# Second phase of a fused state-space and mixture-of-experts kernel: other distances between its steps, more buffers and uneven last groups

**Trace summary.** The page is one execution under the profiler, slowest core; times in us unless marked ns, Lnnn a source line. Parts: engine busy times, 40 slices in busy tenths (PEclk is TensorE's granted clock), DMA queues, the critical chain, the costliest instruction groups (busy, mean ns, idle before and its releaser), DMA issues.

```text
span 199.7 us, 3998 instructions
## 1 busy us (share of the span) xinstructions
PE 150.0 (75%) x896; PEld 134.8 (68%) x896; DVE 125.6 (63%) x529; ACT 113.8 (57%) x373; POOL 108.4 (54%) x133
## 2 busy tenths in 40 slices
PE   3579999999999999432203999999999999980000
PEld 3579999999999999422203788888888888840000
DVE  4840566898988988769650037758666966775000
ACT  2301568687888887914420354677786777763300
POOL 4403000525888787887872000476867687678850
PEclk9999999999999999955555799999999999998555
DMA  5999995899998927532393560443553544211100
GB/s 202 202 148 383 278 310 203 229 215 249 297 272 268 269 81 174 118 120 79 117 266 71 152 166 2 108 141 111 151 159 99 181 138 133 90 75 79 79 32 0
DMA packets 20794, 32.17 MB, mean 161 GB/s; under 512 B 3103, under 2 KB 15649, under 8 KB 20772
## 3 DMA queue, kind: packets, MB, share of 16 engines
q1 hardware_dynamic: 14416, 17.78, 30.2%
q0 software_dynamic: 4560, 12.62, 22.4%
q10 hardware_dynamic: 1796, 1.52, 4.5%
HBM read 18.11 MB, written 10.53 MB: 143 GB/s over the span
## 4 chain that ended last, share of the span: by engine, by line
PE 48%; POOL 18%; issue 14%; DMA 6%; DVE 6%; ACT 3%; POOLq 1%; SPq 1%; ACTq 0%; DVEq 0%
PE ps L966 17%; PE ps L853 12%; POOL sorted_rows L448 11%; PE ps L958 9%; PE ps L946 4%; POOL rstd L424 3%; PE ps L953 3%; DMA wz<-in_wdbc 2%; POOL out L467 2%; DMA sorted_rows<-rows,dest 1%; DMA out<-fout,token 1%; DVE wz_hi L519 1%; PE ps L858 1%; DVE x1p L586 1%; DMA fr<-sorted_rows 1%
## 5 line engine op out<-in xcount | busy, mean ns | idle before, releaser
L467 POOL DMA_INDIRECT out<-fout,token x39 | 38.7, 992 | 18.5 <-issue 8.5
L966 PE MATMUL ps<-w_gu,fxt 128*128 x156 | 40.1, 380 | 0.0
L448 POOL DMA_INDIRECT sorted_rows<-rows,dest x32 | 33.9, 1058 | 11.0 <-issue 10.7
L966 PEld LDWEIGHTS ps<-w_gu,fxt 128*128 128x128 f32 x156 | 29.4, 190 | 4.0 <-issue 0.2
L361 ACT ACTIVATE fout<-x2p,fnm,frs 128x256 f32<-128x256 f32 x39 | 22.8, 592 | 8.8 <-DVE fnm L798 6.5
L791 DVE SCALAR_TENSOR_TENSOR hid<-ps,fr,silu_g 128x128 f32<-128x128 f32 x39 | 13.6, 348 | 20.4 <-ACT silu_g L355 20.4
L958 PE MATMUL ps<-w_dn,hidt 128*128 x78 | 24.5, 395 | 0.2 <-issue 0.2
L355 ACT ACTIVATE silu_g<-ps,fr 128x128 f32<-128x128 f32 x39 | 14.3, 368 | 17.3 <-PE ps L966 17.3
L284 ACT ACTIVATE az<-ps 128x256 f32<-128x256 f32 x32 | 12.0, 381 | 20.5 <-PE ps L858 20.5
L462 POOL TENSOR_TENSOR frs<-fve,minus_half 128x4 f32<-128x4 f32 (+1 forms) x10 | 10.3, 1031 | 19.0 <-DVE fve L818 18.8
L344 ACT ACTIVATE fxt<-ps 128x256 f32<-128x256 f32 x39 | 14.5, 372 | 9.0 <-PE ps L946 9.0
(11 more groups left out here) (145 smaller groups left out, 366.3 us busy)
## 6 DMA issues: line engine op xcount, KB each, us to landing
fr<-sorted_rows SPq DMA_DIRECT2D x39, 129.0 KB, 2.3
xts<-in_xt SPq DMA_DIRECT2D x8, 512.0 KB, 6.8
xbo<-in_x SPq DMA_DIRECT2D x8, 512.0 KB, 7.4
xbo<-bo_rows POOLq DMA_DIRECT2D x8, 512.0 KB, 7.3
w_gu<-in_wgu SPq DMA_DIRECT2D x8, 256.0 KB
w_dn<-in_wdn SPq DMA_DIRECT2D x8, 128.0 KB
sorted_rows<-empty_row ACTq DMA_DIRECT2D x5, 129.0 KB, 4.9
out<-fout,token POOLq DMA_INDIRECT x39, 2.4
```

The source lines that it names most:

```text
L448: pool.indirect_dma_start(sorted_rows[:, :], bass.IndirectOffsetOnAxis(dest[:, p2.slot, b:b + 1], axis=0), rows[:, p2.slot, b, :], None).t ...
L467: pool.indirect_dma_start(out[:, :], bass.IndirectOffsetOnAxis(token[:, half, i:i + 1], axis=0), fout[:, old % RO, :], None, bounds_check= ...
L966: mm = pe.matmul(ps[:, h, 0:2 * F], fxt[:, cur % RT, kc, :], w_gu[:, bass.ds(experts[cur], 1), kc, :].rearrange("p a n -> p (a n)"), start ...
```

**Timings so far.**

| what | value |
|---|---|
| time, median of 3 runs (lowest, highest) | 201.26 us (200.46, 201.41) |
| the profiled execution: time, span of the trace | 201.98 us, 199.7 us |
| busy share of the span: PE, DVE, ACT, POOL | 75%, 63%, 57%, 54% |
| mean of one gate product `hid` on DVE (L791) | 348 ns |
| mean of one normalisation `fout` on ACT (L361) | 592 ns |
| mean of one store's work on POOL (L467) | 992 ns |
| mean of one power `frs` on POOL (L462) | 1031 ns |
| PE busy in 120 to 130 us / 180 to 185 us | 10.00 us / 0.00 us |

**Computes.**

```python
def _layernorm(x, axis=-1, eps=1e-05):
    return (x - mean(x)) / sqrt(var(x) + eps)

# first block: delta = softplus(x @ Wd + bd); a scan over time with 16 states; y = sum(h * C) * x
x = _layernorm(x + (y @ Wo + bo))
# second block: top-1 expert of x @ gate_w.T, weight rw = sigmoid(top logit)
for e in range(n_exp):
    xs = x * (rw * mask_e)[:, None]
    out = out + (xs @ w_up[e].T) * silu(xs @ w_gate[e].T) @ w_down[e].T
x = _layernorm(x + out)
```

**Modification.** The residual and the statistics come 3 steps behind the gate product instead of 4, the negated mean 7 steps behind a group's last tile instead of 5, and normalisation and store 10 instead of 9. GpSimd's power comes 4 steps behind the group's last tile instead of 5, ahead of that step's store. There are six buffers of group values instead of two, 20 of `fr` instead of 12 and 16 of `x2p` instead of 8. The groups are eight of 4 tiles, then 3, 2, 1 and 1, instead of nine of 4 and one of 3.

```diff
-    RF, RP, RO, RT = 12, 8, 4, 4
-    GROUP = 4
-    GROUPS = -(-ST // GROUP)
-
-    RES_LAG, NMR_LAG, OUT_LAG = 4, 5, 9
+    RF, RP, RO, RT = 20, 16, 4, 4
+    GROUP, RG = 4, 6
+
+    RES_LAG, NMR_LAG, OUT_LAG = 3, 7, 10
...
-        fst, fmv = sb("fst", [P, 2, 6]), sb("fmv", [P, 2, GROUP, 2])
-        fve, frs, fnm = sb("fve", [P, 2, GROUP]), sb("frs", [P, 2, GROUP]), sb("fnm", [P, 2, GROUP])
-        token = sb("token", [P, 2, GROUP], i32)
+        fst, fmv = sb("fst", [P, 2, 6]), sb("fmv", [P, RG, GROUP, 2])
+        fve, frs, fnm = sb("fve", [P, RG, GROUP]), sb("frs", [P, RG, GROUP]), sb("fnm", [P, RG, GROUP])
+        token = sb("token", [P, RG, GROUP], i32)
...
+        sizes = [GROUP] * 8 + [3, 2, 1, 1]
+        firsts = [sum(sizes[:g]) for g in range(len(sizes))]
+
         def group(n):
 
-            return n // GROUP, n // GROUP % 2, n % GROUP, n % GROUP == GROUP - 1 or n == ST - 1
+            g = max(g for g in range(len(sizes)) if firsts[g] <= n)
+            return g, g % RG, n - firsts[g], n == firsts[g] + sizes[g] - 1
+
+        def done_with(g):
+
+            return firsts[g] + sizes[g]
...
             def ffn_step(t):
-                std, old = t - NMR_LAG, t - OUT_LAG
+                std, old = t - RES_LAG - 1, t - OUT_LAG
                 if 0 <= std < ST and group(std)[3]:
                     g, half, i, _ = group(std)
                     pool.wait_ge(fve_ready, g + 1)
-                    if g >= 2:
-                        pool.wait_ge(fout_ready, (g - 1) * GROUP)
+                    if g >= RG:
+                        pool.wait_ge(fout_ready, done_with(g - RG))
                     pool.tensor_tensor(frs[:, half, 0:i + 1], fve[:, half, 0:i + 1], minus_half[:, 0:i + 1], ALU.pow).then_inc(frs_ready, 1)
...
                     if last:
-                        if g >= 2:
-                            for r in range(GROUP):
-                                dve.wait_ge(out_stored[r], 16 * (g - 1))
-                        first = g * GROUP % RF
+                        if g >= RG:
+                            for n in range(firsts[g - RG], done_with(g - RG)):
+                                dve.wait_ge(out_stored[n % RO], 16 * (n // RO + 1))
+                        first = firsts[g] % RF
```

More of the change, by code:

```diff
@@ L253, in _ @@
                     sp.wait_ge(x2p_ready, n - RF + 1)
-                    sp.wait_ge(tok_ready, (n - RF) // GROUP + 1)
+                    sp.wait_ge(tok_ready, group(n - RF)[0] + 1)
                 sp.dma_start(fr[:, n % RF, :], sorted_rows.rearrange("(t p) r -> t p r", p=P)[bass.ds(at, 1), :, :].rearrange("t p r -> p (t r)"))\
@@ L469, in ffn_step @@
                         .then_inc(out_stored[old % RO], 16)
-            for t in range(NMR_LAG, ST + OUT_LAG):
+            for t in range(RES_LAG + 1, ST + OUT_LAG):
                 ffn_step(t)
@@ L795, in ffn_step @@
                     dve.wait_ge(frs_ready, g + 1)
-                    if g >= 2:
-                        dve.wait_ge(fout_ready, (g - 1) * GROUP)
+                    if g >= RG:
+                        dve.wait_ge(fout_ready, done_with(g - RG))
                     dve.scalar_tensor_tensor(fnm[:, half, 0:i + 1], fmv[:, half, 0:i + 1, 0], -1.0, frs[:, half, 0:i + 1], ALU.mult, ALU.mult)\
@@ L804, in ffn_step @@
                     if last:
-                        if g >= 2:
-                            for r in range(GROUP):
-                                dve.wait_ge(out_stored[r], 16 * (g - 1))
-                        first = g * GROUP % RF
+                        if g >= RG:
+                            for n in range(firsts[g - RG], done_with(g - RG)):
+                                dve.wait_ge(out_stored[n % RO], 16 * (n // RO + 1))
+                        first = firsts[g] % RF
                         dve.tensor_copy(token[:, half, 0:i + 1], fr[:, first:first + i + 1, token_col].bitcast(i32)).then_inc(tok_ready, 1)
                     dve.wait_ge(fst_ready, res + 1)
-                    if g >= 2:
-                        dve.wait_ge(fnm_ready, g - 1)
+                    if g >= RG:
+                        dve.wait_ge(fnm_ready, g - RG + 1)
                     dve.bn_aggr(fmv[:, half, i, :], fst[:, res % 2, :]).then_inc(fmv_ready, 1)
@@ L815, in ffn_step @@
                         dve.wait_ge(fmv_ready, res + 1)
-                        if g >= 2:
-                            dve.wait_ge(frs_ready, g - 1)
+                        if g >= RG:
+                            dve.wait_ge(frs_ready, g - RG + 1)
                         dve.tensor_scalar(fve[:, half, 0:i + 1], fmv[:, half, 0:i + 1, 1], EPS, None, ALU.add).then_inc(fve_ready, 1)
```

**Forecast.** The tensor engine was taken to set the second phase's pace, then GpSimd's one-by-one stores the end. The terms -2.6 + 1.4 + 1.0 - 0.2 = -0.4 took 201.26 to about 200.8 us, range 199.0 to 202.2.

**Effect.**

| | before | after |
|---|---|---|
| time, median of 4 runs (lowest, highest) | 201.33 us (200.46, 203.37) | 205.11 us (204.95, 205.61) |
| the profiled execution: time, span | 201.98, 199.7 us | 205.61, 203.3 us |
| busy share: PE, DVE, ACT, POOL | 75, 63, 57, 54% | 74, 63, 56, 54% |
| first gate product begins | 112.11 us | 111.97 us |
| last silu begins | 176.76 us | 178.64 us |

A forecast was written before the change was run, and what follows sets the result against it.

The forecast's parts named there:

- VectorE's wait for the power goes away: Second phase, groups of four tiles: VectorE's 1.35 us wait for the power vanishes; six groups give about 2.6 us off.
- ScalarE must wait in that step: Step of negated mean and group's first normalisation: ScalarE waits for one hid and one fnm with handovers, about 0.65 us.
- 0.53 us of this can be absorbed: Before the tensor engine wants hidt: 0.53 us of ScalarE's wait absorbed, about 0.2 us lost in seven groups, 1.4 us.
- the drain starts 1.0 us later: After the last silu: store 28 must follow hid, fnm and its normalisation, about 1.4 to 1.6 us, 1.0 us later.
- the small powers save 0.1 to 0.2 us: Drain of the stores: three short powers replace two longer ones, about 0.1 to 0.2 us less.
- The other side: Tensor engine's path: ScalarE's wait costs as much per group as VectorE's did, the later drain start stays: 202.1 us.

**Why the prediction was wrong.**

**The main cause.** The kernel became slower, 205.11 us instead of 201.33, where 200.8 was forecast. The change puts the negated mean (fnm) 7 steps behind a group's last tile and the normalisation (fout) 10 steps behind each tile. In a group of four the first tile is 3 older than the last, so both fall into one step. There ScalarE must wait until VectorE has made hid and fnm of that same step (0.49 us), and its copies for the tensor engine, of the transposed tokens (fxt) and of the transposed gate product (hidt), come late. The tensor engine cannot go on without the copy of hidt. This costs about 0.65 us in each of seven groups, 4.6 us in all between gate products 10 and 38 (50.23 us instead of 28 x 1.63), where the kernel before lost 2.6 us (48.21 us). With the negated mean at 6 and nothing else altered, the changed kernel took 200.86 us instead of 205.11; with only the negated mean moved onto the step of its first user, the kernel before took 203.65 instead of 201.38. The second part of the loss is the drain of the stores, which starts 1.83 us later after the last silu.

**That VectorE's wait for the power goes away: right.** It took 1.35 us in the group that was read, and in the steady steps nothing is left of it. The 2.6 us given for it were about right: with the coincidence gone, four tiles took 6.53 us instead of 6.93, and from gate product 10 to 38 it took 46.33 us (negated mean at 6) and 45.89 us (negated mean at 7, normalisation and store at 11) instead of 48.21, so 1.9 and 2.3 us less.

The forecast let this wait cost time by one way, a late gate product and then a late transpose. There is a second. In the timeline of the kernel before ScalarE's normalisation waits for the late mean as well, and its copy of hidt ends together with the gate product:

```profile
154.95 0.60 ACT L361 ACTIVATE fout<-x2p,fnm,frs 128x256 f32<-128x256 f32 x1 [0.22 <-DVE fnm L798]
...
155.71 0.34 DVE L791 SCALAR_TENSOR_TENSOR hid<-ps,fr,silu_g 128x128 f32<-128x128 f32 x1
155.73 0.26 ACT L350 ACTIVATE hidt<-ps 128x128 f32<-128x128 f32 x1
...
156.13 0.30 PE L953 MATMUL ps<-ident,hid 128*128 128x128 f32 x1
```

The transpose begins 0.08 us after hid's end and 0.14 us after the copy's end. In all six such groups the copy ended 0.14 to 0.15 us ahead of the transpose, as it did in the changed kernel where hid had long been ready; after a late hid alone, in the drain, the transpose followed in 0.06 us. So the copy held back by ScalarE's wait was probably what the transpose waited for here too, and the change made this very wait longer. But with the copy alone in time the late hid would have held the transpose to within 0.03 us of the same moment, and no run separates the two.

**That ScalarE must wait in that step, by about 0.65 us: right.** Its normalisation begins 0.86 us after the start of silu instead of 0.27, 0.59 us later, of which 0.49 us is the wait for the mean. The Trainium skill, PSUM — Partial Sum Buffer, section "Engine vs sequencer instructions", says that ScalarE's queue is strictly first in, first out; the trace agrees, since the transposes for fxt were done at 150.08 us and were copied only at 151.26, behind the normalisation that waited until 150.76.

**That 0.53 us of this can be absorbed, so that 0.2 us is lost per group and 1.4 us in all: the step that failed.** It went wrong twice. The forecast read the slack up to the down product, which needs hidt. But ahead of it the tensor engine transposes the next hid into the only PSUM area for it, and this must wait until the copy of the last hidt has emptied it. In the kernel before:

```profile
152.05 0.28 ACT L350 ACTIVATE hidt<-ps 128x128 f32<-128x128 f32 x1
...
152.67 0.27 PE L953 MATMUL ps<-ident,hid 128*128 128x128 f32 x1
...
154.38 0.27 PE L953 MATMUL ps<-ident,hid 128*128 128x128 f32 x1
```

Up to that transpose the slack was 0.42 us in the step that the forecast read (copy ends at 153.96) and 0.34 us in the step before it (152.33 to 152.67); at the place of the step that was read, the other five groups have 0.35 to 0.37. Of this 0.14 us is the handover, so about 0.2 us can be absorbed. In the changed kernel the copy of hidt comes 0.61 us later after its step's silu than in an ordinary step (151.53 - 149.90 against 149.28 - 148.26), and 0.4 us is lost ahead of the transpose (0.62 us behind the transposes of `fr` instead of 0.21). Then the forecast gave a price only to what was left of the wait. After it, the next weight load begins 0.22 us behind the transpose instead of 0.01, and the gate product comes 0.2 us later still; in one of the seven groups this part was 0.34 us. Together this is about 0.6 us where ScalarE waits, 0.75 us in that one group, and 0.65 us in the mean of the seven with all other losses, against 0.2 in the sum: 4.6 us instead of 1.4.

The Trainium skill, TensorE: Matmul & The Clock Gate, section "Step-by-step: what each phase is for", says that matmuls that follow each other hide their fill and drain, while one by itself pays for them. The direction agrees with the 0.2 us here (0.34 in the one group); that this is their mechanism no run shows.

**That the drain starts 1.0 us later: too small.** From the last silu to the store of tile 28, the first store after it, it was 0.43 us before and 2.26 after, 1.83 us more. The chain of silu, hid, fnm and normalisation took 1.45 us, as the forecast had it. What it left out is the 0.81 us from the normalisation's end to the start of the store's work on GpSimd. The kernel before had it too (176.39 to 177.19), but there tile 28 was normalised a step before the last silu, so that the handover ran beside it:

```profile
175.79 0.60 ACT L361 ACTIVATE fout<-x2p,fnm,frs 128x256 f32<-128x256 f32 x1 [0.29 <-DVE fnm L798]
```

**That the small powers save 0.1 to 0.2 us: not borne out, and without weight.** From store 28 to the last store it took 14.66 instead of 14.76 us, which agrees in size by luck. With the old groups put back in the changed kernel it took 14.68 us, so the small powers gave 0.02 us of it, and the whole kernel took 205.03 us instead of 205.11.

**The other side.** The prediction's worst case was that ScalarE's wait costs as much per group as VectorE's did, 202.1 us. It costs more (about 0.65 against 0.45 us), and the drain's start is 0.8 us later than assumed, so the result lies above that case too. The sum with measured terms: 2.0 us more between gate products 10 and 38, 1.83 us more to store 28, 0.1 us less in the drain, and a start 0.14 us sooner at gate product 10 (127.51 against 127.65 in the chains of waits). This makes 3.6 us, the difference of the last stores.

**What the corrected kernel still gives back.** With the negated mean at 6 the last silu is 1.79 us sooner than before (174.97), but the last store only 0.25 us (191.70 against 191.95). Tile 28's store begins 2.06 us after that silu. Ahead of it stand the store of tile 27 (174.96 to 175.93), which in the kernel before began 1.01 us ahead of the last silu, and the power of the group of three (175.95 to 176.84). So the whole change, without its flaw, is worth about 0.4% (200.86 against 201.38 us; ratio 0.996, interval 0.9934 to 0.9986).

**What to carry to other kernels.**

Where engines walk through steps in program order, check for each pair of producer and consumer on different engines in which step they meet, for the first tile of a group as well as for the last. Two in one step make the consumer wait for all that the producer has ahead of it. Taking a wait from an engine with slack can lengthen one on an engine that feeds the pacing engine, and cost more than it saved. When reading slack, look for the first instruction of the pacing engine that needs anything of the late one, a freed buffer too, and count in what the restart costs beside the wait; and count a distance that lengthens the drain at the drain's own pace.

**What the runs showed of the hardware.**

A short wait of the tensor engine cost more than its own length. In the changed kernel seven transposes waited for a copy on ScalarE, each for 0.21 to 0.23 us by the timeline. Each came about 0.4 us later behind the transposes of `fr` than in an ordinary step (0.60 to 0.62 instead of 0.21 to 0.22), and the weight load that follows it began 0.22 us after it (0.35 in one) instead of mostly 0.00 to 0.02, so 0.2 us more was lost after the wait. The same 0.22 to 0.29 us followed the six late transposes of the kernel before. What delays that load the runs do not show.

From the end of a normalisation on ScalarE to the start of the store's work on GpSimd, with GpSimd idle, it took 0.79 us, in the changed kernel (151.36 to 152.15) and in that with the old groups (179.85 to 180.64). From the end of a copy on ScalarE to the transpose that waited for it on the tensor engine it took 0.14 to 0.15 us.
